# Loading the second attention's values from inside the first mixture of experts instead of at the head of the program

## The chip, the cores and the metric

The kernel runs on all 8 cores of one Trainium2 chip. Each core takes 2 of the 16 batches and all of the weights; the cores don't exchange anything. The time is the device time of one launch in microseconds (us), set by the slowest core. The engines are PE (TensorE, matmuls), ACT (ScalarE), DVE (VectorE), POOL (GpSimd) and SP (SyncE), which here only issues transfers (DMA).

## What is computed

Four pairs of attention and feed-forward layer, each added to x (16 x 100 x 256) after a layer norm. The context has 1444 tokens of 256 features in each batch.

```python
x = x + _L0_xattn_ref(_layernorm(x), ctx_2048, Wq, Wk, Wv)       # 32 heads of 8
x = x + _L0_ffn_ref(_layernorm(x), Wr, Wg, Wu, Wd)               # 8 experts, top 2, width 256
x = x + _L1_xattn_ref(_layernorm(x), ctx_2048, mask)             # one head of 256, no weights
x = x + _L1_ffn_ref(_layernorm(x), Wr, Wg, Wu, Wd)               # 8 experts, top 2, width 256
x = x + _L2_xattn_ref(_layernorm(x), ctx_2048, Wq, Wk, Wv, Wo)   # 16 heads, 4 key/value heads
x = x + _L2_ffn_ref(_layernorm(x), wg, w1, v1, w2)               # 32 experts, top 8, width 96
x = x + _L3_xattn_ref(_layernorm(x), ctx_2048, wq, wk, wv, wo)
x = x + _L3_ffn_ref(_layernorm(x), kernel, bias)                 # quantised layer
```

The second attention (`_L1_xattn_ref`) takes the context itself as its keys and its values: `readout = einsum('bsm,bmd->bsd', attn, memory_tokens)`. The values are the raw context of the core's 2 batches.

## The kernel before

The stages run one after the other, each on all engines: a0 (first attention, 32 heads), m0 (first mixture), w1 (second attention), m1 (second mixture), g2, m2, p3, w3 and a quantised layer q3. Each engine has its own list of instructions, written stage by stage, and semaphores tie them together. Nothing reorders them.

**SP's list.** All transfers are issued by SP, in the order in which they are written, into one hardware queue. At the head (`prefetch` in `heads32`, lines 951 to 960) come x, two weights, the transposed context `h_ctxT` in three pieces, then five groups of expert weights `W` (line 986), the three router weights `Wr`, and last, through `soon(sp)`, `c1.load` (lines 1269 to 1276): the values of the second attention. For each of the 2 batches it issues one transfer of 1280 KB (line 1272) and two of 82 KB (line 1275), 1444 KB a batch, in rows of 1 KB.

**Expert weights.** `ExpertWeights` holds five slots of two chunks each. A mixture is a loop over chunks: 16 in m0. Chunk c projects (line 1081) with its gate and up weights and folds (line 1088) three steps later with its down weights. `run_sp` of a mixture (line 1040 and after) waits until the two chunks of group n have been folded, loads the next group into the slot that this frees, and then runs what `loads` names for this n. In m0 that is the mask after n = 0, `gw.load_soon` after n = 4 and `gw.load` after n = 7 (weights of g2, some 5 MB). The group loaded at n has number n + 5, so that groups 5, 6 and 7, the last of m0, are loaded at n = 0, 1 and 2, and group 7 is used by chunk 14.

**The values' place.** They lie in the room LATE, above what a0 and m0 use, in both versions. PE waits for them (`values_in`, 48 for each batch) in `values` of `wide_attention`, and first uses them at line 1561.

**a0 on PE.** For each of 24 tiles (12 a batch) of context tokens PE runs one projection of the tile (line 637), transposes (line 651), scores (line 673) and products with values (line 690), all in small matmuls. A step is one tile. `keep_warm` (line 131) adds matmuls whose results nobody reads.

Of the kernel before, what the change touches and what calls it, by code (L numbers as in the profile page):

```python
# [27 lines left out]
P = 128  # L28
DC = D // P
MT = -(-M // P)  # L30

LAST = M - P * (MT - 2)
MSZ = [P] * (MT - 2) + [LAST // 2, LAST - LAST // 2]
MOFF = [sum(MSZ[:t]) for t in range(MT)]
# [58 lines left out]
class Room:  # L93
# [5 lines left out]
    def sb(self, name, shape, dt=F32):  # L99
        size = SIZES[dt]  # L100
        for n in shape[1:]:
            size *= n
        t = self.k.nc.alloc_sbuf_tensor_at(name, shape, dt, offset=self.at)
        self.at += -(-size // 32) * 32
        assert self.at <= self.end, (name, self.at, self.end)
        return t
# [830 lines left out]
    return stage  # L937


def heads32(k, x_dram, WqT_dram, ctxT_dram, WkvT_dram, Wr_drams, weights, room, soon):  # L940

    sb = lambda name, shape, dt=F32: room.sb(f"h0_{name}", shape, dt)
    Wq = sb("Wq", [P, DC, D])
    Wkv = sb("Wkv", [P, DC, 2 * D])
    ctxT = sb("ctxT", [P, B, DC, M])
    qbd = sb("qbd", [P, 2, G0, 4, S], F16)
    vs = sb("vs", [P, VS, H0, HD0 + 1])
    cleared = k.sem("h0_cleared")
    wq_in, wkv_in, ctx_in = k.sem("h0_wq_in"), k.sem("h0_wkv_in"), [k.sem(f"h0_ctx_in{n}") for n in range(3)]

    def prefetch(sp):
        sp.dma_start(Wq[:], WqT_dram.rearrange("(c p) n -> p c n", p=P)).then_inc(wq_in, 16)
        sp.dma_start(Wkv[:], WkvT_dram.rearrange("(c p) n -> p c n", p=P)).then_inc(wkv_in, 16)
        for n, (b, at) in enumerate(((0, slice(0, MOFF[PIECE])), (0, slice(MOFF[PIECE], M)), (1, slice(0, M)))):
            sp.dma_start(ctxT[:, b, :, at], ctxT_dram[b].rearrange("(c p) m -> p c m", p=P)[:, :, at]).then_inc(ctx_in[n], 16)
        for n in range(SLOTS):
            weights.load(sp)
        for Wr, dram in zip(k.Wr, Wr_drams):
            sp.dma_start(Wr[:], dram.rearrange("(c p) n -> p c n", p=P)).then_inc(k.wr_in, 16)
        soon(sp)  # L960

    start = Setup(k, x_dram, prefetch, vs, qbd, cleared, (6, 7))
    k.context.begin(room, ctxT, Wkv)
    return heads32_attention(k, room, start, Wq, Wkv, ctxT, wq_in, wkv_in, ctx_in, vs, qbd, cleared)
# [7 lines left out]
class ExpertWeights:  # L972
# [9 lines left out]
    def load(self, sp):  # L982

        n = self.loaded
        if n < len(self.groups):
            sp.dma_start(self.W[:, n % SLOTS], self.groups[n]).then_inc(self.arrived[n % SLOTS], 16)
            self.loaded += 1
# [245 lines left out]
class Context:  # L1233
# [31 lines left out]
    def load_mask(self, sp):  # L1265
        keep = self.mask_dram.bitcast(U8).unsqueeze(0).to_broadcast([S, B, M])
        sp.dma_start(self.keep[:], keep).then_inc(self.mask_in, 16)

    def load(self, sp):
        full = (MT - 2) * P  # L1270
        for b in range(B):
            sp.dma_start(self.values[:, b, 0:MT - 2, :],
                         self.ctx_dram[b][0:full, :].rearrange("(t p) d -> p t d", p=P)).then_inc(self.values_in[b], 16)
            for t in (MT - 2, MT - 1):
                sp.dma_start(self.values[0:MSZ[t], b, t, :],
                             self.ctx_dram[b][MOFF[t]:MOFF[t] + MSZ[t], :]).then_inc(self.values_in[b], 16)


AFTER = -1
# [1110 lines left out]
def program(nc, x, ctx, ctxT, mask, L0_WqT, L0_WkvT, L0_Wr, L0_W, L1_Wr, L1_W,  # L2390
            L2_Wq, L2_Wk, L2_Wv, L2_Wo, L2_qw, L2_kw, L2_WrT, L2_W,
            L3_WqT, L3_WkT, L3_WvT, L3_WoT, L3_kernelT, L3_bias, out):
    with ExitStack() as stack:
        k = Kernel(nc, stack)
        weights = ExpertWeights(k, (L0_W, L1_W, L2_W))

        LATE = HIGH - VALUES
        WEIGHTS = LATE - GROUPED
        room = lambda at, end=HIGH: Room(k, at, end)
        free = k.room.at  # L2400
        masks = room(free, WEIGHTS)
        c1 = Context(k, "1", room(LATE), ctx, masks, mask)
        gw = GroupedWeights(k, room(WEIGHTS, LATE), L2_Wq, L2_Wk, L2_Wv, L2_Wo, L2_qw, L2_kw)
        c3 = Context(k, "3", room(LATE), ctx)
        ww = WideWeights(k, room(WEIGHTS, LATE), L3_WqT, L3_WkT, L3_WvT, L3_WoT, L3_kernelT, L3_bias)

        a0 = heads32(k, x, L0_WqT, ctxT, L0_WkvT, (L0_Wr, L1_Wr, L2_WrT), weights, room(free, LATE), c1.load)
        m0 = mixture(k, "m0", masks, a0, k.Wr[0], k.wr_in, weights, 0, 8, 2, 256, limit=7.0,
                     loads={0: c1.load_mask, 4: gw.load_soon, 7: gw.load}, beside=c1)
        w1 = wide_attention(k, "w1", masks, m0, c1)  # L2410
        m1 = mixture(k, "m1", room(free, WEIGHTS), w1, k.Wr[1], k.wr_in, weights, 16, 8, 2, 256, loads={}, beside=gw)
        g2 = grouped_attention(k, room(free, WEIGHTS), room(LATE), m1, gw)
        m2 = mixture(k, "m2", room(free, WEIGHTS), g2, k.Wr[2], k.wr_in, weights, 32, 32, 8, 96, loads={2: ww.load, 8: c3.load}, beside=ww)
        last = room(free, WEIGHTS)
        p3 = wide_projections(k, "p3", last, m2, ww)
        q3 = QuantisedLayer(k, last, ww, out)
        w3 = wide_attention(k, "w3", last, p3, c3, new=ww, after=q3)

        for stage, then in zip((a0, m0, w1, m1, g2, m2), (m0, w1, m1, g2, m2, p3)):
            stage.following = then.ln  # L2420

        with nc.Block() as block:
            @block.sync
            def _(sp):
                a0.sp(sp)
                m0.sp(sp)
                m1.sp(sp)
                m2.sp(sp)
                q3.sp(sp)

            @block.tensor
            def _(pe):
                a0.pe(pe)
                m0.pe(pe)
                w1.pe(pe)
                m1.pe(pe)
                g2.pe(pe)
                m2.pe(pe)
                p3.pe(pe)
                w3.pe(pe)  # L2440
                q3.pe(pe)

            @block.scalar
            def _(act):
                a0.act(act)
                m0.act(act)
                w1.act(act)
                m1.act(act)
                g2.act(act)
                m2.act(act)  # L2450
                p3.act(act)
                w3.act(act)
                q3.act(act)

            @block.vector
            def _(dve):
                a0.dve(dve)
                m0.dve(dve)
                w1.dve(dve)
                m1.dve(dve)  # L2460
                g2.dve(dve)
                m2.dve(dve)
                p3.dve(dve)
                w3.dve(dve)
                q3.dve(dve, w3.added)

            @block.gpsimd
            def _(pool):
                a0.pool(pool)
                m0.pool(pool)  # L2470
                m1.pool(pool)
                m2.pool(pool)
# [41 lines left out]
```

## Time and profile before

| what | us |
|---|---|
| median of 3 runs | 608.72 |
| lowest and highest of them | 607.94, 609.56 |
| the profiled execution | 607.84 |
| span of its slowest core, from first to last instruction | 605.8 |
| what lies around the span in it | 2.04 |
| spans of its 8 cores | 604.1 to 605.8 |

The stages can be told by their lines in PE's timeline of core 2: a0 to 142 us, m0 to 183 us, w1 to 208 us, m1 after it, and w3 and the last layer from 569 us. PE is busy 96% of the span, DVE 72%, ACT 58%, POOL 12%. PE is thus the engine to look at, and the time that PE doesn't work is what other things cost.

### The profile page before, as it was taken

Reading aid. Unit: us, or ns where it says so; the run is one execution under the profiler, and the core shown is the slowest. Engines: PE = TensorE matmul, PEld = TensorE weight load, DVE = VectorE, ACT = ScalarE, POOL = GpSimd, SP = SyncE. Lnnn points to the kernel's source line nnn. Section 1 sums busy time; section 2 is a strip of 40 time slices with the busy share of each in tenths; the row PEclk is TensorE's granted clock in tenths of the full one; section 3 lists DMA queues with packets and bytes.
Section 4 is the critical chain, followed back from the end, with each engine's and each line's share of the span. In section 5 each row is a group of like instructions: output and inputs, shape, how many; then the busy total and the mean of one; then the engine's idle time right before and its main releaser. Section 6 shows DMA issues by size and latency. Waiting matters only on the chain.

```text
span 605.8 us, 17025 instructions; the slowest of 8 cores (604.1 to 605.8 us)
## 1 busy us (share of the span) xinstructions
PE 579.7 (96%) x7037; PEld 452.6 (75%) x7037; DVE 435.0 (72%) x1120; ACT 351.9 (58%) x779; POOL 70.9 (12%) x117
## 2 busy tenths in 40 slices
PE   8889999999999999999999999999999999999995
PEld 5457776778996899555578887655688888999774
DVE  6958988765447465698789887897889886355445
ACT  5868888884223332587677775675777763223340
POOL 3311422110330023100000000000000001232000
PEclk9989999999999999999999999999999999999999
DMA  8950000000369315400000000000000000494300
GB/s 233 328 165 4 4 4 4 5 4 2 124 210 340 119 53 199 167 1 1 0 2 2 1 2 2 1 1 1 1 2 2 1 2 2 157 265 135 99 4 15
DMA packets 17606, 40.30 MB, mean 67 GB/s; under 512 B 1938, under 2 KB 12054, under 8 KB 17274
## 3 DMA queue, kind: packets, MB, share of 16 engines
q1 hardware_dynamic: 17530, 39.22, 20.0%
q8 instruction: 56, 0.92, 0.6%
q14 instruction: 20, 0.16, 0.1%
HBM read 39.01 MB, written 0.20 MB: 65 GB/s over the span
## 4 chain that ended last, share of the span: by engine, by line
PE 79%; DVE 11%; ACT 5%; issue 3%; DMA 1%; SPq 0%; DVEq 0%; ACTq 0%
PE psum L1081 12%; PE psum L1970 8%; PE psum L1912 8%; PE psum L1994 7%; PE psum L1088 6%; PE psum L673 5%; PE psum L690 5%; PE psum L1979 5%; PE psum L637 4%; DVE g_least L2198 3%; PE psum L1931 2%; PE psum L2009 2%; PE psum L1958 2%; PE psum L1561 2%; PE psum L1557 2%
## 5 line engine op out<-in xcount | busy, mean ns | idle before, releaser
L762 ACT ACTIVATE a_pr<-psum 128x800 f32<-128x800 f32 (+1 forms) x96 | 76.7, 833 | 16.7 <-PE psum L673 16.0
L1081 PE MATMUL psum<-XT,W 128*128 128x200 f32 x448 | 84.8, 334 | 0.0
L1150 POOL TENSOR_TENSOR m_h<-m_hu,m_WB 128x200 f32<-128x200 f32 x56 | 37.7, 677 | 395.1 <-ACT m_WB L1134 345.8
L1081 PEld LDWEIGHTS psum<-XT,W 128*128 128x128 f32 x448 | 75.4, 190 | 0.1
L2093 ACT ACTIVATE g_pr<-psum,g_nb,g_pos 100x512 f32<-100x512 f32 x64 | 60.4, 948 | 16.7 <-DVE g_least L2198 16.7
L1970 PE MATMUL psum<-g_KT,g_QT 128*100 128x512 f16 (+1 forms) x288 | 69.1, 367 | 0.6 <-DVE g_QT L2182 0.6
L1912 PE MATMUL psum<-g_Wkv,ctx_parts 128*128 128x512 f16 (+1 forms) x288 | 68.8, 379 | 0.7 <-DVE g_V L2188 0.7
L2104 ACT ACTIVATE g_pt<-psum 128x400 f16<-128x400 f32 (+2 forms) x128 | 48.7, 417 | 28.9 <-PE psum L1979 26.4
L690 PE MATMUL psum<-a_pr,h_vs 128*9 128x100 f32 (+1 forms) x1536 | 57.9, 252 | 4.1 <-issue 4.1
L1120 ACT ACTIVATE m_th<-psum 128x200 f32<-128x200 f32 x56 | 18.9, 337 | 69.7 <-PE psum L1081 69.7
L673 PE MATMUL psum<-h_qbd,a_kt 128*32 128x400 f16 (+1 forms) x736 | 54.4, 340 | 2.7 <-ACT a_pr L762 1.8
L1200 DVE SCALAR_TENSOR_TENSOR m_a<-m_th,psum 128x200 f32<-128x200 f32 x56 | 20.2, 361 | 49.9 <-ACT m_th L1120 49.8
L2198 DVE TENSOR_SCALAR_CACHE_REDUCE g_least<-psum,g_neg,g_mx 100x512 f32<-100x512 f32 x64 | 48.7, 762 | 9.9 <-PE psum L1970 5.8
L1994 PE MATMUL psum<-g_pt,g_V 128*128 128x200 f16 (+1 forms) x576 | 54.5, 249 | 0.0
L1994 PEld LDWEIGHTS psum<-g_pt,g_V 128*128 128x128 f16 (+1 forms) x576 | 50.1, 98 | 4.4
L690 PEld LDWEIGHTS psum<-a_pr,h_vs 128*9 128x9 f32 (+1 forms) x1536 | 41.3, 91 | 15.3 <-issue 8.0
L2206 DVE SCALAR_TENSOR_TENSOR g_pt<-psum,g_pt 128x400 f16<-128x400 f32 (+2 forms) x128 | 51.3, 458 | 1.5 <-ACT g_pt L2104 1.5
L1979 PE MATMUL psum<-ident,g_pr 100*128 100x100 f32 (+1 forms) x384 | 48.8, 250 | 2.0 <-DVE g_pt L2206 1.5
L1979 PEld LDWEIGHTS psum<-ident,g_pr 100*128 100x128 f32 (+1 forms) x384 | 40.6, 137 | 12.4 <-issue 3.8
L1912 PEld LDWEIGHTS psum<-g_Wkv,ctx_parts 128*128 128x128 f16 (+1 forms) x288 | 28.7, 101 | 26.1 <-DVE g_V L2188 1.7
L1088 PE MATMUL psum<-m_h,W 128*128 128x200 f32 x224 | 46.3, 335 | 0.0
L1970 PEld LDWEIGHTS psum<-g_KT,g_QT 128*100 128x100 f16 x288 | 33.0, 124 | 16.5 <-DVE g_QT L2182 1.6
(277 smaller groups left out, 975.5 us busy)
## 6 DMA issues: line engine op xcount, KB each, us to landing
W<-in_L_W SPq DMA_DIRECT2D x28, 768.0 KB, 5.3
c_values<-in_ctx SPq DMA_DIRECT2D x4, 1280.0 KB
g_Wq<-in_L_Wq SPq DMA_DIRECT2D x1, 2048.0 KB, 15.4
g_Wo<-in_L_Wo SPq DMA_DIRECT2D x1, 2048.0 KB, 21.4
h_ctxT<-in_ctxT SPq DMA_DIRECT2D x1, 1444.0 KB, 14.4
h_ctxT<-in_ctxT SPq DMA_DIRECT2D x1, 932.0 KB, 10.3
c_values<-in_ctx SPq DMA_DIRECT2D x8, 82.0 KB
h_Wkv<-in_L_WkvT SPq DMA_DIRECT2D x1, 512.0 KB, 5.6
```

What stands on the lines that cost most here:

```text
L673: last = nc.tensor.matmul(k.psum[rows, SC + 2 * (r % 2) + g % 2, 0:4 * S], kt[:, n % 2, g, rows], qbd[:, b, g, :, :].rearrange("p h n -> p ...
L690: last = nc.tensor.matmul(k.psum[32 * h:32 * h + HD0 + 1, PV + g // 4, (g % 4) * S:(g % 4 + 1) * S], vs[0:MSZ[t], n % VS, 4 * g + h, :], p ...
L762: nc.scalar.activation(pr[0:m, n % 2, r, :, :], k.psum[0:m, bank:bank + 2, 0:4 * S], ACT.Exp).then_inc(exp_done, 1)
L1081: last = nc.tensor.matmul(k.psum[:, at + c % BUF, 0:T], weights.gate_up(first + c, n, w), k.XT[:, w, :], start=(w == 0), stop=(w == DC - 1))
L1088: last = nc.tensor.matmul(k.psum[:, Y, o * T:(o + 1) * T], weights.down(first + c, o), h[:, c % BUF, :], start=(c == 0 and o == 0), stop=( ...
L1912: last = nc.tensor.matmul(out, k.context.parts[:, b, x, c, MOFF[t]:MOFF[t] + m], gw.Wkv[:, kv, y, c, :], start=(c == 0 and j == 0), stop=( ...
L1970: last = nc.tensor.matmul(k.psum[0:S, SC + g, 0:n], QT[:, q, h, :], KT[:, key, h // GRP, g * BANK:g * BANK + n], start=(j == 0), stop=(j = ...
L1979: last = nc.tensor.transpose(k.psum[0:MSZ[t], TR + g, (t % TB) * S:(t % TB + 1) * S], pr[:, h % 2, MOFF[t]:MOFF[t] + MSZ[t]], k.ident[0:S, ...
L1994: last = nc.tensor.matmul(k.psum[:, out_bank(p, b), 0:2 * S], V[0:MSZ[t], v, t, g * HD2:(g + 1) * HD2], pt[0:MSZ[t], p % 2, x, t, :, :].re ...
L2093: nc.scalar.activation(pr[:, h % 2, at], k.psum[0:S, SC:SC + NS, :].rearrange("p g n -> p (g n)")[:, at], ACT.Exp, scale=gw.pos[0:S, 0:1], ...
L2198: nc.vector.tensor_scalar(least[:, 0:n], k.psum[0:S, SC + g, 0:n], gw.neg[0:S, 0:1], mx[:, h % 2, g - 1:g] if g else None, ALU.mult, ALU.m ...
L2206: last = nc.vector.scalar_tensor_tensor(lo, src, P_GROW, hi, ALU.mult, ALU.subtract)
```

## The change

`heads32` no longer issues the values at its end. `Context` gets `load_batch`, which issues the three transfers of one batch, and two callers of it, which m0's `loads` names at n = 1 (batch 0) and n = 3 (batch 1). So each batch goes out behind the second and the fourth group of expert weights that m0 loads. The last attention's values (`c3.load`) are issued as before.

```diff
-def heads32(k, x_dram, WqT_dram, ctxT_dram, WkvT_dram, Wr_drams, weights, room, soon):
+def heads32(k, x_dram, WqT_dram, ctxT_dram, WkvT_dram, Wr_drams, weights, room):
...
-        soon(sp)
...
+    def load_batch(self, sp, b):
+        full = (MT - 2) * P
+        sp.dma_start(self.values[:, b, 0:MT - 2, :],
+                     self.ctx_dram[b][0:full, :].rearrange("(t p) d -> p t d", p=P)).then_inc(self.values_in[b], 16)
+        for t in (MT - 2, MT - 1):
+            sp.dma_start(self.values[0:MSZ[t], b, t, :],
+                         self.ctx_dram[b][MOFF[t]:MOFF[t] + MSZ[t], :]).then_inc(self.values_in[b], 16)
+
+    def load_first(self, sp):
+        self.load_batch(sp, 0)
+
+    def load_second(self, sp):
+        self.load_batch(sp, 1)
+
     def load(self, sp):
...
         for b in range(B):
...
+            self.load_batch(sp, b)
...
-                     loads={0: c1.load_mask, 4: gw.load_soon, 7: gw.load}, beside=c1)
+                     loads={0: c1.load_mask, 1: c1.load_first, 3: c1.load_second, 4: gw.load_soon, 7: gw.load}, beside=c1)
```

Only SP's list changes. Here it is before, from the context at the head to the weights of g2 in m0:

```order
 L955 DMA h_ctxT<-in_ctxT 128x2x1444
 L986 DMA W<-in_L_W 128x1536 x5
 L959 DMA Wr_62<-in_L_Wr 128x2x8
 L959 DMA Wr_63<-in_L_Wr 128x2x8
 L959 DMA Wr_64<-in_L_WrT 128x2x32
 L1272 DMA c_values<-in_ctx 128x10x256
 L1275 DMA c_values<-in_ctx 82x256 x2
 L1272 DMA c_values<-in_ctx 128x10x256
 L1275 DMA c_values<-in_ctx 82x256 x2
 L986 DMA W<-in_L_W 128x1536
 L1267 DMA c_keep<-in_mask 100x2888
 L986 DMA W<-in_L_W 128x1536 x4
```

The head ends with the four rows of values. And this is the same stretch of the changed kernel, from the router weights on:

```order
 L959 DMA Wr_64<-in_L_WrT 128x2x32
 L985 DMA W<-in_L_W 128x1536
 L1266 DMA c_keep<-in_mask 100x2888
 L985 DMA W<-in_L_W 128x1536
 L1270 DMA c_values<-in_ctx 128x10x256
 L1273 DMA c_values<-in_ctx 82x256 x2
 L985 DMA W<-in_L_W 128x1536 x2
 L1270 DMA c_values<-in_ctx 128x10x256
 L1273 DMA c_values<-in_ctx 82x256 x2
 L985 DMA W<-in_L_W 128x1536
 L1775 DMA g_raw<-in_L_Wk 128x2x512
```

The transfers of batch 0 now stand ahead of weight groups 7 and 8, those of batch 1 ahead of group 9 and of `g_raw`. The lists of PE, ACT, DVE and POOL hold the same instructions in the same order.

## Rows read from the trace of the kernel before

**Rows 1.** Spans and clocks of three of the eight cores.

```profile
core 1: 605.3 us, clock 0.997
core 2: 605.8 us, clock 0.995
core 4: 604.7 us, clock 0.997
```

**Rows 2.** SP's timeline, core 2: start us, us it took, what was issued.

```profile
17.42 4.24 SPq L1272 DMA_DIRECT2D c_values<-in_ctx  x1
...
30.57 6.36 SPq L1275 DMA_DIRECT2D c_values<-in_ctx  x2
```

**Rows 3.** Windows, core 2: stretch, engines' busy time, granted clock, DMA share, GB/s.

```profile
30.00:35.00 5.00, 3.68 (x90) 1.91 (x83) 3.19 (x8) 3.49 (x7) 0.96 (x2) 1.00 1.01 301
35.00:40.00 5.00, 3.62 (x72) 3.03 (x75) 2.23 (x6) 1.68 (x2) 0.00 (x0) 0.68 0.66 183
```

**Rows 4.** PE's timeline, core 2; in brackets the idle time before, and its end.

```profile
30.51 1.90 PE L637 MATMUL psum<-h_Wkv,h_ctxT 128*32 128x512 f32 x16
...
36.38 0.44 PE L690 MATMUL psum<-a_pr,h_vs 128*9 128x100 f32 x11 [2.69 <-issue]
...
39.71 2.29 PE L637 MATMUL psum<-h_Wkv,h_ctxT 128*32 128x512 f32 x16
```

**Rows 5.** PE's timeline of core 1.

```profile
31.66 1.90 PE L637 MATMUL psum<-h_Wkv,h_ctxT 128*32 128x512 f32 x16
...
35.61 0.44 PE L690 MATMUL psum<-a_pr,h_vs 128*9 128x100 f32 x11 [0.77 <-issue]
...
37.83 1.90 PE L637 MATMUL psum<-h_Wkv,h_ctxT 128*32 128x512 f32 x16
...
41.82 0.40 PE L651 MATMUL psum<-ident,a_ks 128*32 128x128 f16 x15 [1.16 <-issue]
...
44.28 1.90 PE L637 MATMUL psum<-h_Wkv,h_ctxT 128*32 128x512 f32 x16
...
49.35 0.83 PE L637 MATMUL psum<-cp_Wkv_parts,ctx_parts 128*32 128x512 f16 x12
```

**Rows 6.** Page, DMA queues: packets, MB, share of the 16 engines.

```profile
q8 instruction: 56, 0.92, 0.6%
```

**Rows 7.** The same of core 1 in 33.0 to 33.5 and 39.0 to 39.5 us.

```profile
q8 instruction: 1, 0.02, 13.1%
...
q8 instruction: 1, 0.02, 13.6%
```

**Rows 8.** PE's waits, core 4, 30.5 to 44 us: us, times, longest.

```profile
PE psum L651 <- issue: 0.9, 1, 0.9
PE psum L690 <- issue: 0.5, 1, 0.5
```

**Rows 9.** SP's timeline in m0, core 2.

```profile
156.98 0.36 SPq L986 DMA_DIRECT2D W<-in_L_W  x1
...
161.78 12.51 SPq L986 DMA_DIRECT2D W<-in_L_W  x4
```

**Rows 10.** DMA issues of 158 to 163 us, core 2: KB, us to landing.

```profile
W<-in_L_W SPq DMA_DIRECT2D x1, 768.0 KB, 4.5
```

**Rows 11.** PE's timeline in m0 and w1, core 2.

```profile
175.79 1.52 PE L1081 MATMUL psum<-XT,W 128*128 128x200 f32 x8
...
196.59 4.53 PE L1561 MATMUL psum<-c_values,w_pt 128*100 128x256 f32 x20 [0.17 <-ACT w_pt L1612]
```

**Rows 12.** Windows of core 2 in m0 and w1.

```profile
160.00:165.00 5.00, 5.00 (x32) 5.00 (x31) 1.46 (x4) 0.91 (x3) 1.74 (x3) 1.00 0.76 280
...
190.00:195.00 5.00, 4.97 (x26) 2.85 (x23) 4.79 (x11) 1.47 (x2) 0.00 (x0) 1.00 0.99 339
```

**Rows 13.** SP's timeline in m2, where c3.load is issued, core 2.

```profile
557.57 5.85 SPq L1275 DMA_DIRECT2D c_values<-in_ctx  x2
```

**Rows 14.** Windows of core 2 in m2, beside those loads.

```profile
555.00:560.00 5.00, 5.00 (x32) 4.71 (x30) 2.35 (x7) 2.75 (x5) 1.74 (x3) 1.00 0.85 263
```

More of the change, by code:

```diff
@@ L1267, in load_mask @@
         sp.dma_start(self.keep[:], keep).then_inc(self.mask_in, 16)
+    def load_batch(self, sp, b):
[9 more added lines that the diff above has]
+        self.load_batch(sp, 1)
     def load(self, sp):
-        full = (MT - 2) * P
         for b in range(B):
[L1272 to L1276, printed above, removed]
+            self.load_batch(sp, b)
 AFTER = -1
@@ L2405, in program @@
         ww = WideWeights(k, room(WEIGHTS, LATE), L3_WqT, L3_WkT, L3_WvT, L3_WoT, L3_kernelT, L3_bias)
-        a0 = heads32(k, x, L0_WqT, ctxT, L0_WkvT, (L0_Wr, L1_Wr, L2_WrT), weights, room(free, LATE), c1.load)
+        a0 = heads32(k, x, L0_WqT, ctxT, L0_WkvT, (L0_Wr, L1_Wr, L2_WrT), weights, room(free, LATE))
         m0 = mixture(k, "m0", masks, a0, k.Wr[0], k.wr_in, weights, 0, 8, 2, 256, limit=7.0,
-                     loads={0: c1.load_mask, 4: gw.load_soon, 7: gw.load}, beside=c1)
+                     loads={0: c1.load_mask, 1: c1.load_first, 3: c1.load_second, 4: gw.load_soon, 7: gw.load}, beside=c1)
         w1 = wide_attention(k, "w1", masks, m0, c1)
```

## The prediction

> **What bounds the kernel now.** I read the spans of the cores first. The time is that of the slowest core, and in the profiled execution it is core 2 with 605.8 us, with core 1 next at 605.3 and the others at 604.7 or less [rows 1]; only core 2 has a lower mean clock. Then I looked for time in which PE doesn't work, since PE is busy 96% of the span and no core waits for another. SP's timeline shows where the values are issued: the first transfer takes SP from 17.42 to 21.66 us, and the last pair from 30.57 to 36.93 [rows 2]. An issue that takes microseconds means that the queue is full, so the transfers move some way behind these times. The windows show the DMA engines all busy in 30 to 35 us, at 301 GB/s, and still 66% busy in 35 to 40 [rows 3].
>
> In that same stretch PE's timeline has gaps that no semaphore ends ("issue"). Core 2 has one of 2.69 us before 36.38 [rows 4], core 1 has 0.77 before 35.61 and 1.16 before 41.82 [rows 5], core 4 has 0.5 and 0.9 [rows 8]. They stand in the middle of a group of equal matmuls whose inputs are there, which excludes a late operand. What is missing is the next instruction. The profile counts 56 instruction packets in the span, of 0.92 / 56 = 0.016 MB each [rows 6], moved by the same DMA engines as the data. On core 1 one such packet starts in 33.0 to 33.5 us and one in 39.0 to 39.5 [rows 7], 2.1 to 2.6 and 2.3 to 2.8 us before PE goes on at 35.61 and at 41.82. So I read the gaps as PE out of code, because its packet came late behind the traffic of the data queue. From 44.28 to 49.35 the traffic is over, and the same step of a0 takes 5.07 us without a gap [rows 5].
>
> The page "DMA: Bandwidth & Descriptors" of the Trainium skill, section "Arbitration", says that a DMA engine takes turns between the queues it has work for, packet by packet. By that rule the instruction packet waits for its turn, not for the whole backlog, and the trace agrees in so far as the gaps are of 0.5 to 2.7 us and not of the 10 us or so that the values take.
>
> **The change part by part.** (1) Removed from the head: six transfers, 2 x 1444 KB = 2.96 MB. At 301 GB/s that is 9.8 us of busy DMA engines, at the end of the head's traffic. Nothing else in the queue stands behind them, so no load comes earlier. Their worth is the gaps. The cost of a gap on the path is read from the distance between the projections (line 637) of neighbouring steps. Core 1 needs 37.83 - 31.66 = 6.17 us for one step with a gap of 0.77, so 5.40 without; then 44.28 - 37.83 = 6.45 with a gap of 1.16; then 5.07 [rows 5]. PE is the engine that a0 waits for in those steps, so a gap costs its whole length. Freed of the values, core 1 gets back between 0.77 + 1.16 = 1.93 (the gaps alone) and 0.77 + (6.45 - 5.07) = 2.15 us. Core 2 needs 39.71 - 30.51 = 9.20 us for the step that core 1 would do in 5.40 [rows 4, 5]. That is 3.80 lost: 2.69 of gap and 1.11 after it, in which the granted clock is 0.68 in the mean, so partly at the lower of the two levels (1.2 GHz against 2.4), and the projection takes 2.29 against 1.90 us [rows 3, 4]. The clock fell after the gap in which PE stood still, and with the gap that goes too. Core 4 gets back 0.5 + 0.9 = 1.4 [rows 8].
>
> So the spans become 605.3 - 2.15 = 603.15 (or 603.4 by the gaps alone) on core 1, 605.8 - 3.8 = 602.0 on core 2, 604.7 - 1.4 = 603.3 on core 4 [rows 1]. The slowest is then at 603.2 to 603.4, in place of 605.8: **2.4 to 2.6 us less**. What is late next is not one gap but the usual difference between cores.
>
> (2) Whether the earlier part of the traffic keeps a gap is the unknown. It could be that PE still runs short once, at the end of the weights, and it could be that such a gap shrinks as well since the backlog behind it is gone. The bounds are those of the gaps seen: a remaining one as on core 4's smallest, 0.5 us [rows 8], or none, and a further gain of about the same size. I take nothing for it and keep plus and minus 0.5 in the range.
>
> (3) Added in m0: the same six transfers, and SP's time for them. After group n = 1 has been folded, SP issues weight group 6 at 161.78 [rows 9] and now three transfers of values behind it. The nearest row for an issue while nothing is waiting in the queue is the one of m2, where the last pair took 5.85 us, with a whole batch ahead of it [rows 13]; for one batch alone it is less. SP has 4 us until n = 2 and would be late by at most 2 there. Behind it in the queue stands weight group 7, which chunk 14 needs at 175.79 [rows 11]. From 161.78 the queue then has to move 0.79 (group 6) + 1.48 (values) + 0.79 MB (group 7) = 3.06 MB; a group of weights now lands 4.5 us after its issue [rows 10]. At the 280 GB/s of this very stretch [rows 12] it takes 10.9 us and at the 263 GB/s of m2 with values moving [rows 14] 11.6, so that group 7 is there by 172.7 to 173.4, some 2.4 to 3.1 us early. That is hidden, cover 2.4 us. Groups 8 and later belong to m1 and have tens of microseconds.
>
> (4) Batch 1 goes out about 170 and lands before 180; w1 first reads values at 196.59 [rows 11]. The cover is more than 15 us for both batches. The weights of g2 move back by at most the time that 1.48 MB needs, 5 us, in a stage that starts long after.
>
> (5) Traffic beside PE's code in m0 and w1. In the head PE runs 90 matmuls in 5 us [rows 3], in m0 32 and in w1 26 in 5 us [rows 12], so a packet of code lasts about three times as long there. At 339 GB/s in w1 PE is busy 4.97 of 5.00, and in m2, beside the last attention's values, 5.00 of 5.00 [rows 12, 14]. I take nothing; the bound from above is one gap of the smallest size, 0.5 us.
>
> **The sum.** Against the profiled execution: 605.8 - 2.6 = 603.2 of span, with the 2.04 around it 605.2. That execution was 0.9 us below the median of 608.72; carried over to the median the forecast is 608.7 - 2.6 = **606.1 us**, 0.43% faster.
>
> **The rivals.** *The long gap is the rule.* The median lies 0.9 us above the profiled execution, so the timed ones may well hold a gap like core 2's on the core that is slowest anyway. Then all of core 2's loss counts, 3.8 us, and perhaps the 0.5 of (2): 604.4. For it speaks that a late packet is a matter of chance and the time is the greatest of eight; against it that core 1, at 605.3, stands in the way in this execution. Chance 0.17.
>
> *Half of it.* The traffic of x, context and weights is 8 MB ahead of the values, and the packet that is late at 33 us may have been held up by the last of that. Then the first gap stays and the second goes: core 1 gets back 1.16 to 1.38, and the time is 607.4. For it: part (2). Against: in 30 to 35 us and later it is mostly values that move, by their issue times [rows 2]. Chance 0.15.
>
> *No gain at all.* The gaps are not due to traffic, and PE has them at these places in any case. The trace speaks against it, as the steps after 44.28 cross such packets without a gap. The time would be 608.7. The page "Runtime: NRT & Kernel Launch" of the Trainium skill, section "Instruction fetch mechanics", says that crossing a 16 KiB block costs next to nothing, "mostly hidden"; by that rule this rival would be right, and by the rows on cores 1 and 2 it holds only where the DMA engines are not full. Chance 0.10.
>
> *Slower: weight group 7 comes late.* If eight cores with weights and values at once fall to 160 GB/s, the 3.06 MB need 19.1 us and group 7 lands at 180.9, 5.1 us after chunk 14 wants it; after such a gap the clock falls, which cost core 2 another 1.1. Less the gain of 2.6 this is 608.7 + 3.6 = 612.3. It decides against me from 3.06 MB / (14.0 + 2.6) us = 184 GB/s downwards, and starts to cost at 218 GB/s. The 183 GB/s in 35 to 40 us [rows 3] is at the tail of a transfer, where the engines are only 66% busy, and no fully busy stretch is below 263. Chance 0.05.
>
> **How the numbers follow.** The forecast has the remaining 0.53, and spans 605.2 to 607.1 by parts (2) and (5) and the scatter of the runs. The range is to leave out the slower case, the case of no gain and little else: 604.4 to 608.1. A measurement of this kernel can tell 0.3% from no change, that is 1.8 us, so faster means below 606.9. Faster takes nearly all of the forecast (0.50) and the long gap (0.17) and little of the half (0.02): 0.69. Same takes the rest of the half, no gain, and the weak end of the forecast: 0.26. Slower 0.05.
>
> **What would show it.** In the changed kernel PE's timelines of all cores should have no "issue" gap over 0.3 us between 32 and 45 us, the steps between projections there should take 5.1 to 5.4 us on every core, and the DMA engines should be idle from about 30 us to 157. Core 2's clock in 35 to 40 us should be 1.00. In m0 chunk 14 should start without a wait for weights, in about 2.03 us a chunk, and w1 should read the values without one. A gap that stays near 35 or 41 us with an idle queue would prove the reading of the gaps wrong; a wait before a projection of m0 would prove part (3) wrong; a gap of "issue" in m0 or w1, part (5).

## The result: 0.32% slower, and the profile after

Over 20 runs of each kernel the changed one has a median of 611.63 us and the one before 609.86. The ratio is **1.0032 with a 95% interval of 1.0019 to 1.0045**; the forecast was 0.43% faster, 606.1 us in a range of 604.4 to 608.1. (The profiled execution of the kernel before, at 607.84, was one of its faster ones.) The ratios, here and below, leave out the slow executions, in which several cores ran at a lower clock; the medians count all. The time lost is not where I looked for the gain.

The spans of the profiled execution after the change, as in [rows 1]:

```profile
core 0: 605.9 us, clock 0.996
core 1: 602.0 us, clock 0.997
core 2: 608.9 us, clock 0.991
...
core 4: 608.4 us, clock 0.993
```

Core 1 is 3.3 us shorter than before, core 2 3.1 us longer. A change of the head alone would not drive them apart like this, so something else differs from core to core.

**The head did what was forecast.** PE's timeline of core 1, the projections of neighbouring steps (before: [rows 5]; line numbers after a0 are shifted by the edit, those of a0 are not):

```profile
30.74 1.90 PE L637 MATMUL psum<-h_Wkv,h_ctxT 128*32 128x512 f32 x16
...
35.82 1.90 PE L637 MATMUL psum<-h_Wkv,h_ctxT 128*32 128x512 f32 x16
...
40.90 1.90 PE L637 MATMUL psum<-h_Wkv,h_ctxT 128*32 128x512 f32 x16
```

The steps take 5.08 us; before they took 6.17 and 6.45. From 31 us on it is 5.07 to 5.09 on every core. And the windows of core 2, where [rows 3] had 301 GB/s and a clock of 0.68:

```profile
30.00:35.00 5.00, 5.00 (x152) 3.19 (x145) 3.88 (x10) 4.33 (x8) 0.91 (x3) 1.00 0.01 3
35.00:40.00 5.00, 5.00 (x152) 3.19 (x144) 4.28 (x10) 4.05 (x8) 0.92 (x3) 1.00 0.03 8
```

PE has no gap, the clock is 1.00 and the DMA engines are idle. The first mixture's router matmuls start at 143.2 us in the mean of the eight cores, against 145.75 before: 2.5 us are won.

**Then the first mixture gives back more.** PE's timeline of core 2 from chunk 13 on:

```profile
170.93 1.52 PE L1080 MATMUL psum<-XT,W 128*128 128x200 f32 x8
172.28 0.84 PE L1087 MATMUL psum<-m_h,W 128*128 128x200 f32 x4
177.27 1.92 PE L1080 MATMUL psum<-XT,W 128*128 128x200 f32 x8 [4.14 <-DMA W<-in_L_W]
178.99 1.54 PE L1087 MATMUL psum<-m_h,W 128*128 128x200 f32 x4
180.32 2.28 PE L1080 MATMUL psum<-XT,W 128*128 128x200 f32 x8
182.44 3.01 PE L1087 MATMUL psum<-m_h,W 128*128 128x200 f32 x16
```

Chunk 14 waits 4.14 us for weight group 7. This wait doesn't exist before. All eight cores have it: 4.14, 3.94, 3.73, 3.27, 2.67, 2.16, 0.56 and 0.25 us, 2.6 in the mean. The longest are on cores 2, 4 and 6, which are the three slowest. After it PE, which had stood still, works at a lower clock, partly at 1.2 GHz in place of 2.4. The windows of core 2 (columns as in [rows 3]) show it:

```profile
165.00:170.00 5.00, 5.00 (x32) 5.00 (x31) 2.60 (x7) 0.68 (x2) 1.59 (x3) 1.00 1.02 285
170.00:175.00 5.00, 3.12 (x19) 2.81 (x17) 1.45 (x4) 0.67 (x2) 1.45 (x3) 1.00 0.95 297
175.00:180.00 5.00, 2.73 (x12) 2.73 (x13) 0.37 (x2) 0.34 (x1) 0.00 (x0) 0.84 0.75 250
180.00:185.00 5.00, 5.00 (x25) 4.81 (x24) 1.08 (x3) 1.62 (x2) 1.21 (x2) 0.81 0.50 155
```

The account of core 2 closes. Chunk 14 started at 175.79 before [rows 11], and would now start 2.83 us earlier (PE is that much ahead at the router), at 172.96. It starts at 177.27, 4.31 late. From chunk 14 to chunk 15 PE takes 3.05 us and not 2.03, and from chunk 15's projection to the last folds 2.12 and not 1.36: another 1.02 + 0.76 at the lower clock. That is 4.31 + 1.02 + 0.76 - 2.83 = 3.3 us behind, and the router matmuls of m1 are at 214.67 against 211.41, 3.26 later. The span is 3.1 longer.

SP's timeline of core 2 in m0, against [rows 9], shows what stands ahead of group 7:

```profile
158.94 0.34 SPq L985 DMA_DIRECT2D W<-in_L_W  x1
159.33 0.44 SPq L1270 DMA_DIRECT2D c_values<-in_ctx  x1
159.81 4.63 SPq L1273 DMA_DIRECT2D c_values<-in_ctx  x2
164.48 3.73 SPq L985 DMA_DIRECT2D W<-in_L_W  x2
```

and the list of DMA issues gives the time to landing of the one at 164.48, group 7, where [rows 10] had 4.5:

```profile
W<-in_L_W SPq DMA_DIRECT2D x1, 768.0 KB, 12.7
```

SP spends 4.63 us on the two small transfers, so that group 7 goes out 5.54 us after group 6 and not 4.06; and then it lands 12.7 us later. The windows of core 2 from the issue of group 6 to that of group 7, and from there to its landing, show what the DMA engines did meanwhile:

```profile
158.94:164.48 5.54, 5.54 (x34) 5.54 (x34) 2.89 (x8) 0.79 (x3) 2.15 (x3) 1.00 0.71 212
164.48:177.22 12.74, 8.64 (x52) 8.33 (x50) 4.56 (x11) 1.57 (x5) 3.31 (x6) 1.00 0.96 287
```

That is 1.2 + 3.7 = 4.8 MB in 18.3 us. Group 6, the values of batch 0 and group 7 are 3.06 MB of it. By the sizes of the packets (6144 bytes for weights, 1024 for values, 2888 for the mask) 0.3 MB more are the mask, issued earlier, and 1.5 MB are transfers that stand behind group 7 in the queue.

### The profile page after: what moved, and what is told of

Same layout as the page of the kernel before. It is cut to its first block, busy times and chain, and to the rows that moved or that the text cites. A ratio compares the mean times of both kernels' runs of the same rounds, so it can differ in the third digit from the quotient of the medians.

```text
span 608.9 us, 17025 instructions; the slowest of 8 cores (602.0 to 608.9 us)
## 1 busy us (share of the span) xinstructions
PE 580.7 (95%) x7037; PEld 450.5 (74%) x7037; DVE 434.6 (71%) x1120; ACT 352.0 (58%) x779; POOL 70.5 (12%) x117
## 4 chain that ended last, share of the span: by engine, by line
PE 77%; DVE 11%; DMA 5%; ACT 5%; issue 2%; SPq 0%; DVEq 0%; ACTq 0%
PE psum L1080 11%; PE psum L1978 8%; PE psum L1920 8%; PE psum L2002 7%; PE psum L1087 6%; PE psum L690 5%; PE psum L673 5%; PE psum L1987 4%; PE psum L637 4%; DVE g_least L2206 3%; DMA h_ctxT<-in_ctxT 3%; PE psum L1939 2%; PE psum L2017 2%; DMA W<-in_L_W 2%; PE psum L1966 2%
## 5 line engine op out<-in xcount | busy, mean ns | idle before, releaser
L2101 ACT ACTIVATE g_pr<-psum,g_nb,g_pos 100x512 f32<-100x512 f32 x64 | 60.4, 948 | 16.7 <-DVE g_least L2206 16.7
L690 PE MATMUL psum<-a_pr,h_vs 128*9 128x100 f32 (+1 forms) x1536 | 55.6, 249 | 1.6 <-issue 1.5
L673 PE MATMUL psum<-h_qbd,a_kt 128*32 128x400 f16 (+1 forms) x736 | 52.1, 336 | 2.4 <-ACT a_pr L762 1.8
L690 PEld LDWEIGHTS psum<-a_pr,h_vs 128*9 128x9 f32 (+1 forms) x1536 | 39.1, 91 | 13.4 <-issue 6.0
```

The lines of the kernel that those rows point to most:

```text
L673: last = nc.tensor.matmul(k.psum[rows, SC + 2 * (r % 2) + g % 2, 0:4 * S], kt[:, n % 2, g, rows], qbd[:, b, g, :, :].rearrange("p h n -> p ...
L690: last = nc.tensor.matmul(k.psum[32 * h:32 * h + HD0 + 1, PV + g // 4, (g % 4) * S:(g % 4 + 1) * S], vs[0:MSZ[t], n % VS, 4 * g + h, :], p ...
L2101: nc.scalar.activation(pr[:, h % 2, at], k.psum[0:S, SC:SC + NS, :].rearrange("p g n -> p (g n)")[:, at], ACT.Exp, scale=gw.pos[0:S, 0:1], ...
```

## Experiments

The theory after this reading: the values of batch 0, ahead of group 7, make it late; both by their bytes and because the transfers of 82 rows load a few DMA engines only, and a group has landed only when the last engine has moved its part. The rival: the shared bandwidth of everything in flight, batch 1 behind group 7 among it.

### Everything behind group 7

```diff
-                     loads={0: c1.load_mask, 1: c1.load_first, 3: c1.load_second, 4: gw.load_soon, 7: gw.load}, beside=c1)
+                     loads={0: c1.load_mask, 2: c1.load_first, 3: c1.load_second, 4: gw.load_soon, 7: gw.load}, beside=c1)
```

> Batch 0 of the values is issued behind the third group of weights that the first mixture loads (n = 2, weight group 7) instead of behind the second; batch 1 stays at n = 3. In the changed kernel chunk 14 waited 0.2 to 4.1 us for group 7. If what is queued ahead of group 7 makes it late, the wait is gone here on all cores, group 7 lands 4.5 to 6 us after its issue, the gain at the head (PE reaches the first mixture 2 to 3 us earlier) stays, and the time is 2.5 us below the kernel before, ratio 0.996. If it is the shared bandwidth of everything in flight in that stretch, batch 0 and 1 behind group 7 slow it as well: chunk 14 still waits 2 us or more and the time is at or above the kernel before.

Measured: 605.11 us against 608.53, **ratio 0.995 (0.993 to 0.9969)**. No core waits for weights in m0; group 7 lands 5.1 us after its issue in the mean. Two of the eight spans:

```profile
core 1: 602.4 us, clock 0.998
core 2: 600.4 us, clock 0.997
```

and PE's timeline of core 2 goes through chunk 15 without a wait:

```profile
170.79 1.18 PE L1080 MATMUL psum<-XT,W 128*128 128x200 f32 x6
171.80 0.84 PE L1087 MATMUL psum<-m_h,W 128*128 128x200 f32 x4
172.48 1.52 PE L1080 MATMUL psum<-XT,W 128*128 128x200 f32 x8
```

Nothing but the place of one batch, one group later, separates this from the changed kernel. So the whole loss is the late group 7, and the gain at the head is real: 0.5% with an interval of 0.3 to 0.7, which holds the forecast. The bandwidth rival falls in its strong form: here both batches move in the same stretch, and nobody waits. This is also the version that beats both kernels.

### The same place, with 80 rows in place of 82

```diff
+        if self.mask_dram is not None:
+            rest = self.ctx_dram[b][full:M, :].rearrange("(t p) d -> p t d", p=MSZ[MT - 1])
+            for rows in (slice(0, 80), slice(80, MSZ[MT - 1])):
+                sp.dma_start(self.values[rows, b, MT - 2:MT, :], rest[rows]).then_inc(self.values_in[b], 16)
+            return
         for t in (MT - 2, MT - 1):
```

Only the second attention has a mask, so the values of the last one are loaded as before.

> The changed kernel, with the two transfers of 82 rows of each batch of the second attention's values cut otherwise: one of 80 rows of both tiles, one of the last 2 rows of both. Same bytes, same places in the queue, same number of transfers. Theory 1: a transfer of 82 rows is spread over few of the 16 DMA engines, these fall behind, and a group of weights has landed only when the slowest engine has moved its part. Then group 7 lands at least 3 us earlier here, chunk 14 waits less than 1 us, SP's issue of the small transfers falls from 4.6 and 9.3 us to under 2, and the time is about 2.5 us below the kernel before. Theory 2: it is the sum of bytes at the bandwidth that eight cores get. Then landing, wait (about 4 us on the worst cores) and time (ratio 1.003) stay as in the changed kernel.

Measured: 607.44 us, ratio 0.9983 (0.9967 to 0.9998). Group 7 lands after 10.5 us in the mean, against 12.1 in the changed kernel, and five cores still wait, 2.11, 1.91, 1.67, 1.26 and 0.32 us. SP's timeline of core 4 shows the part that went as expected for batch 0:

```profile
159.51 0.43 SPq L1270 DMA_DIRECT2D c_values<-in_ctx  x1
159.99 1.63 SPq L1275 DMA_DIRECT2D c_values<-in_ctx  x2
```

For batch 1 the two small transfers still hold SP for 3.7 to 6.5 us, where I had expected under 2. I expected group 7 at least 3 us earlier and got 1.6, no wait over 1 us and got up to 2.11, and a time 2.5 us below the kernel before and got 1.1. SP is on time again, though: on every core group 7 goes out 4.06 us after group 6. So the uneven transfers are a part of the delay, and this is between what the two theories as I had put them wanted.

### The same cut, at the head of the kernel before

The edit is the one above, in `load` of the kernel before and for the second attention only.

> The kernel before, with only the same cut into 80 and 2 rows, at the head. If the gaps of PE in 30 to 42 us come from DMA engines that fell behind (an instruction packet is on one of them), they shrink to under half, 0 to 1 us in all for a core, and the time is 1 to 2 us below the kernel before. If they come from the traffic as such, they stay at 1.4 to 3.2 us a core and the time is the same.

Measured: 609.09 us against 608.53, ratio 1.0019 (1.0000 to 1.0038). PE's gaps stay: 2.42 us on core 1, 1.87 on core 6, 1.70 on core 2.

```profile
35.96 0.44 PE L690 MATMUL psum<-a_pr,h_vs 128*9 128x100 f32 x11 [2.42 <-issue]
```

Between 33 and 42 us the gaps of a core add up to 0.83 to 2.42 us, 1.6 in the mean, against 1.8 in the kernel before. On two cores they are under the 1.4 that I had set as the least for this case, but they are not halved: PE's gaps at the head come in the main from the traffic as such, not from the engines that fall behind.

### Half of the change: batch 1 at the head, batch 0 ahead of group 7

```diff
+        soon(sp)
...
-        a0 = heads32(k, x, L0_WqT, ctxT, L0_WkvT, (L0_Wr, L1_Wr, L2_WrT), weights, room(free, LATE))
+        a0 = heads32(k, x, L0_WqT, ctxT, L0_WkvT, (L0_Wr, L1_Wr, L2_WrT), weights, room(free, LATE), c1.load_second)
...
-                     loads={0: c1.load_mask, 1: c1.load_first, 3: c1.load_second, 4: gw.load_soon, 7: gw.load}, beside=c1)
+                     loads={0: c1.load_mask, 1: c1.load_first, 4: gw.load_soon, 7: gw.load}, beside=c1)
```

> Half of the change: batch 1 is loaded at the head as before, batch 0 in the first mixture behind n = 1, ahead of group 7. By theory 1, and by any theory in which only what is ahead of group 7 counts, chunk 14 waits as in the changed kernel (up to 4 us). If the transfers of batch 1 behind group 7 take its bandwidth (theory 2), the wait falls to under 2 us. At the head the traffic ends about 5 us earlier than before, so PE's gap near 41 us goes and the one near 35 stays in part: half of the gain.

Measured: 610.61 us, ratio 1.0039 (1.0022 to 1.0057). Seven cores wait at chunk 14, up to 2.51 us, and group 7 lands after 11.2 us in the mean. The longest wait is between the 4 us and the under 2 us that I had set for the two theories, and the mean wait is 1.4 us against 2.6. So batch 1, which stands behind group 7, delays it by 0.9 us of landing time, but most of the delay is there without it. At the head the gap near 41 us is gone on all cores and the one near 35 is there on five, 0.77 to 1.59 us. That is the half I had expected, and it ties each gap to traffic at that moment.

### Only the small transfers ahead of group 7

`load_batch` is cut into its large and its small transfers; n = 1 issues the small ones of batch 0, n = 2 its large one.

```diff
     def load_first(self, sp):
-        self.load_batch(sp, 0)
+        self.load_small(sp, 0)
+
+    def load_other(self, sp):
+        self.load_big(sp, 0)
...
-                     loads={0: c1.load_mask, 1: c1.load_first, 3: c1.load_second, 4: gw.load_soon, 7: gw.load}, beside=c1)
+                     loads={0: c1.load_mask, 1: c1.load_first, 2: c1.load_other, 3: c1.load_second, 4: gw.load_soon, 7: gw.load}, beside=c1)
```

> Of batch 0 only the two transfers of 82 rows (0.17 MB together) are issued ahead of weight group 7, behind n = 1; the large one goes behind n = 2, batch 1 behind n = 3. If bytes at the shared bandwidth make group 7 late, 0.17 MB are worth 0.6 us: group 7 lands about 5 us after its issue as in the kernel before, no core waits at chunk 14, and the time is that of the kernel with everything behind group 7 (ratio 0.995). If the small transfers load a few DMA engines only (82 rows can be dealt out evenly to 2, not to 16), each of these has 84 KB more to move, 4 to 5 us at a sixteenth of 300 GB/s: group 7 lands 7 to 10 us after its issue, still in time (it has 10 us), so that the time is again near 0.995, but the landing time and SP's issue tell the two apart.

Measured: 605.68 us, ratio 0.9955 (0.9937 to 0.9974), no wait. Group 7 lands 6.0 to 7.8 us after its issue, 6.9 in the mean, against 4.5 in the kernel before and 5.1 with everything behind it. On core 4:

```profile
W<-in_L_W SPq DMA_DIRECT2D x1, 768.0 KB, 6.8
```

I had expected about 5 us, or 7 to 10 with the few engines; it is nearer to the second, and mostly under it. The run with everything behind group 7 is the fairer measure, since there as here values are moved behind it: against its 5.1 us the 0.17 MB cost 1.8 us of landing time (2.3 against the kernel before), three times the 0.6 that the bytes are worth at 280 GB/s.

### The same with 80 and 2 rows

The edit of the last run, with the cut into 80 and 2 rows, here for both attentions that load values; the other one loads them at 550 us.

> As the run with only the small transfers ahead of weight group 7 (there it landed 6.0 to 7.8 us after its issue, 2.3 more than the 4.5 of the kernel before, for 0.17 MB), but with the rows cut into 80 and 2. If the 82 rows lie on few DMA engines, the delay goes: group 7 lands 4.5 to 5.5 us after its issue. If 0.17 MB in rows of 1 KB cost this much however they are dealt out, it stays at 6 to 8.

Measured, in one execution: 605.52 us. Group 7 lands after 4.2 to 6.2 us, 5.1 in the mean. On core 4:

```profile
W<-in_L_W SPq DMA_DIRECT2D x1, 768.0 KB, 4.4
```

That is the landing time with nothing of the values ahead: the cost of the small transfers, 1.8 us, is gone. The same bytes, at the same place, in the same number of transfers: what makes the difference is how 82 and 80 rows are dealt out to the DMA engines.

The Trainium skill, page "DMA: Bandwidth & Descriptors", section "Why a DMA increments its semaphore by 16 and not by 1", says that a transfer is spread over the largest number of engines up to 16 that divides its slowest dimension, and that it counts as landed when each of them has finished. By that rule 82 rows go to 2 engines and 80 rows to 16, and this pair of runs agrees, with 6.9 against 5.1 us; which engines moved the rows no trace shows.

### Only the large transfer ahead of group 7

```diff
     def load_first(self, sp):
-        self.load_small(sp, 0)
+        self.load_big(sp, 0)
...
     def load_other(self, sp):
-        self.load_big(sp, 0)
+        self.load_small(sp, 0)
```

> The counterpart: of batch 0 only the large transfer (1.31 MB, 128 rows) is issued ahead of weight group 7, the two of 82 rows go behind n = 2. Expected like the cut into 80 and 2 rows at the same place: group 7 lands 8.5 to 10 us after its issue, since 1.31 MB at 280 GB/s are 4.7 us, chunk 14 waits 0 to 2 us, ratio about 0.998. If the few-engine transfers were all of the delay, it lands within 6 us and nobody waits, ratio 0.995. If they were none of it, it lands in 12 us and the ratio is 1.003 as in the changed kernel.

Measured: 605.48 us, ratio 0.9956 (0.9941 to 0.9972). Group 7 lands after 7.9 to 11.1 us, 9.9 in the mean, and three cores wait 1.07, 0.61 and 0.47 us. On core 4:

```profile
W<-in_L_W SPq DMA_DIRECT2D x1, 768.0 KB, 11.1
```

As expected in the landing time (4.8 us more than with everything behind it, where 1.31 MB at 280 GB/s are 4.7), though the ratio is better than the 0.998 I gave it. The large transfer alone brings the group to the edge: it has 10.0 us between its issue and chunk 14.

### Behind group 7, with 80 rows in both attentions

The first edit (n = 2 for batch 0) and the second (80 and 2 rows) together, the second for both `Context` objects.

> A version meant to be the best: values behind group 7 (batch 0 at n = 2, batch 1 at n = 3) and, in both attentions that load values, 80 and 2 rows in place of 82 and 82. Nothing that PE waits for stands behind these transfers, so I expect the same time as with the order alone, ratio 0.995, 605.1 us or up to 0.5 us less; SP's issues of small transfers get shorter by more than half. If the few-engine transfers also slowed PE's code in the last attention, up to 1 us less.

Measured: 605.47 us, ratio 0.9954 (0.9935 to 0.9973). The same as the order alone, as expected: once nothing that PE waits for in m0 stands behind the values, how they are dealt out has no price that these runs can tell. In this execution four cores wait 0.36 to 1.53 us for weights in m2, near 538 us, and none do with the order alone. Those weights stand ahead of the last attention's values in the queue, so the cut isn't their cause; what is stays open.

### The changed kernel again

No edit against the changed kernel.

> The changed kernel once more, unchanged, to see whether the wait of chunk 14 for group 7 repeats: at least five of eight cores wait over 2 us, group 7 lands 10 to 13.5 us after its issue, and the ratio to the kernel before is 1.002 to 1.005. If the waits were an accident of one execution, few cores have them here.

Measured: 610.30 us against 608.92, ratio 1.003 (1.0013 to 1.0046). All eight cores wait at chunk 14: 4.14, 3.47, 3.06, 2.62, 2.33, 1.94, 1.48 and 0.63 us. Group 7 lands after 10.7 to 13.1 us, 11.9 in the mean. It isn't an accident, though which core has the longest wait changes from one execution to the next.

### The landing time of group 7, in one table

| what stands ahead of group 7, from n = 1 | landing, mean of 8 cores, us | longer than before |
|---|---|---|
| nothing (kernel before) | 4.5 | |
| nothing, values behind it | 5.1 | 0.6 |
| small transfers of batch 0, 80 and 2 rows | 5.1 | 0.6 |
| small transfers, 82 rows each | 6.9 | 2.3 |
| large transfer | 9.9 | 5.4 |
| all of batch 0, 80 and 2 rows | 10.5 | 6.0 |
| all of batch 0, batch 1 at the head | 11.2 | 6.6 |
| all of batch 0 (the changed kernel) | 12.1 | 7.5 |

Each row is the mean of one execution. The changed kernel's second one gave 11.9, and the kernel before with 80 and 2 rows at the head 4.2 where 4.5 stands here, so that 0.3 us between rows say nothing. The two parts of batch 0, each alone, add 2.3 and 5.4 = 7.7 us, and together they add 7.5. Counted from the 5.1 with values behind, which is the fairer start for both, they add 1.8 and 4.8 = 6.6, and together 7.0. To that comes SP's own lateness: group 7 is issued 4.7 us after group 6 in the mean, not 4.06, since SP is held by the small transfers.

## Why the prediction was wrong, by its own steps

**Part (1), the head: right in kind, a little small in size.** The gaps at 35 and 41 us are gone on every core, and core 2's low clock with them. I had put the free step at 5.40 us, what the first of core 1's steps took without its gap; it is 5.08, so that more came back: over the two steps with gaps 2.5 us on core 1, 4.5 on core 2 and 1.9 on core 4, where I had 2.15, 3.8 and 1.4. That the mean at the router is 2.5, beside a forecast of 2.6 for the slowest core, is partly luck. The order-only run shows the whole of it without the loss: 3.0 us (0.995 of 608.5, between 1.9 and 4.3), against the 2.6 forecast.

**Part (2): a gap at the end of the weights stays**, near 29 us, of 0.26 to 0.81 us on six cores, 0.46 in the mean of eight. In the kernel before all eight have it, 0.20 to 1.09 us, 0.70 in the mean. I had carried it at nothing; it gave back 0.2.

**Part (3) failed**: "group 7 is there by 172.7 to 173.4, some 2.4 to 3.1 us early. That is hidden, cover 2.4 us." In the time of the kernel before this is a landing 6.9 us after the issue. It was 12.1. The step that failed is the term of 10.9 us for 3.06 MB at 280 GB/s, from the issue of group 6 to the landing of group 7: it took 16.7 us in the mean of the eight cores. The DMA engines were only a little slower than that, they moved 4.4 MB in that time, at 262 GB/s. They moved 1.2 MB of what stands behind group 7 before it had landed (0.7 to 1.5 on a core), and my sum counted only what stands ahead. With 80 and 2 rows at the same place it was 0.7 MB, with nothing ahead 0.2. In the terms of the sum, three things were mis-sized.
- I let the queue drain without a pause from the issue of group 6 on, at 280 GB/s. But [rows 10] already said that one group of 0.79 MB needs 4.5 us from issue to landing. When group 7 was issued 4 us after group 6, hardly any of the values had moved (0.06 to 0.26 MB of 1.48; core 2 was at 212 GB/s till then), and their large transfer counts with its full length: 5.4 us measured (4.8 from the 5.1 with values behind), where my sum left 6.9 - 4.5 = 2.4 for all of batch 0.
- The two transfers of 82 rows I counted by their bytes, 0.6 us. They cost 2.3 (1.8 from the 5.1 with values behind). [Rows 13] had the sign of it: 5.85 us of SP's time for two transfers of 82 KB.
- SP's lateness I bounded by 2 us and then left out of the sum; it was 0.6 us in the mean and 1.5 on core 2.

With these terms it is 4.5 + 5.4 + 2.3 + 0.6 = 12.8 us after the due time of the issue, or 5.1 + 4.8 + 1.8 + 0.6 = 12.3, against a cover of 10.0: late by 2.3 to 2.8 in the mean, where 2.6 was measured. These terms are fitted afterwards; that they add up is no test of the account, the runs that take them away one by one are.

**The rival that came true** is "weight group 7 comes late", to which I gave 0.05. What it says of PE was right: chunk 14 waits, and the clock falls after the wait. Its price, 5.1 us and 1.1 of low clock on paper, came near the 4.31 and 1.78 of core 2, but by luck, since it was worked out for 160 GB/s. Its condition was wrong: I made it depend on the bandwidth falling below 218 GB/s, and on core 2 it was 287 from the issue of group 7 to its landing. The engines were busy, but in good part with bytes that stood behind group 7; the runs with 82 and 80 rows show one reason for it. A rate of all 16 engines doesn't say when one transfer lands.

**Part (4) held**: w1 doesn't wait for values. **Part (5) held** too: no gap of "issue" appears in m0 or w1.

**"Half of it" and "no gain at all"** are excluded by the order-only run and by the gaps at the head. One reason that I gave against the second doesn't hold, though: that the later steps of a0 run without a gap. Near 131 and 135 us every core of the kernel before has two gaps, of 0.38 to 0.90 us, that no semaphore ends, with at most 7 GB/s moved beside them, and every core of the changed kernel has the two as well, some 1 to 4 us earlier. On core 2, before:

```profile
136.21 0.25 PE L690 MATMUL psum<-a_pr,h_vs 128*9 128x100 f32 x1 [0.66 <-issue]
```

So gaps of this kind need no traffic; those at 35 and 41 us went with it, these stayed, and what makes them stays open. *The long gap is the rule* stays possible: the 3.0 us of the order-only run, 1.9 to 4.3 by its interval, hold the 2.6 of the forecast as well as its 4.3.

**How it adds up.** 2.5 us won at the head in the mean; 2.6 us of wait in the mean lost in m0, with the low clock behind it; and since the time is that of the slowest core, it is the core with the longest wait that counts, on core 2 with 4.3 and another 1.8 at the lower clock.

What stays open: why the wait differs so much between cores, 0.25 to 4.14 us, with the same list of transfers. That the traffic of eight cores gets in its own way would fit, but no run tested it. That PE ran out of code in the gaps at the head was read from its packets and the gaps, and no run tested it apart from the traffic: half the traffic left one of the two gaps near 35 and 41 us, and with none of it both were gone.

## What to carry to other kernels

When a transfer is put into a queue, ask for the deadline of the very next thing behind it, and take its landing time (issue to landing, from the trace) plus the full length of what is now ahead, without crediting the time between the issues unless the queue is known to drain in it. Even that is a lower bound, as part of what stands behind is moved too. Put optional loads behind the last one that somebody waits for in this stage: here one group later is worth 0.8% of the time, by the ratios of 0.995 and 1.0032. And give transfers a row count that divides evenly over the DMA engines, above all where something with a deadline follows.

## What the runs showed of the hardware that I had not expected

- Two transfers of 82 rows, 0.17 MB together, put off the landing of the next 0.79 MB by 1.8 us (6.9 against 5.1); cut into 80 and 2 rows, not at all (5.1).
- With 1.31 MB in rows of 1 KB ahead of it, a group of weights lands 4.8 to 5.4 us later, depending on whether values stand behind it in the run compared with. So these move at 245 to 275 GB/s in effect.
- A good part of what stands behind a transfer in the same queue can be moved before this has landed: on core 2 of the changed kernel 1.5 MB of the 4.8 MB moved from the issue of group 6 to the landing of group 7.
- Beside full DMA engines PE had gaps that no semaphore ends with 90 matmuls in 5 us at 301 GB/s, and none in the mixture with 32 in 5 us at 285. Two more such gaps, near 131 and 135 us, stand beside idle DMA engines, in both kernels.
